# A rebuilt prologue in an attention and gated feed-forward layer: late weight splits, early scores, maxima 13 steps ahead

## What was changed

- The number of steps by which maxima run ahead is 13, not 16. The maxima of a pair end at its predecessor's step 2; their splitting, transposing and placing move from steps 0 to 4 of a pair to steps 3 to 5. The prologue takes 52 tiles of maxima, not 64, and the last sequence 12 more.
- In the prologue only the weights of queries, keys and values are split, the high part on ScalarE and the rest on VectorE. All other weights are split on GpSimd at step 36 of the first sequence, and the cell's start and the gate rows are made there as well.
- TensorE does the first 13 pieces of the prologue (to the second value projection), then starts the scores, and does one remaining piece behind each step of them. The buffers of these pieces are chosen so that they don't meet the scores'.
- The first sequence is loaded in two halves, and the bias columns ahead of the modulation weights and the weights; the memsets of the value buffers and of the operand stack are cut to the parts needed or moved; the broadcast of silu is made later, just ahead of the scores.

The diff is cut: new semaphores, and the lines of the gate rows, which move unchanged, are left out.

```diff
 STEPS = GROUPS * KT
+LEAD = 13
 BANKS = 3
...
 NORM1_APPLY = range(12, 16)
+PREPARE_POST = 36
...
         self.size = tuple(n)
+        self.places = [self.place(n) for n in range(len(self.plan))] if self.by_turns else []
...
     def of_steps(self):
-        free = [i for i in range(STEPS) if i % KT not in (2, 3)]
+        free = [i for i in range(STEPS) if i % KT not in (2, 4)]
         dense = [(n, k) for n, ks in self.POST + self.QKV + self.FFN for k in ks]
...
             if self.qkv or hp < GROUPS - 1:
-                plan.append((hp * KT + 3, "maxT", hp))
+                plan.append((hp * KT + 4, "maxT", hp))
         return sorted(plan)
+
+    def place(self, n):
+
+        if self.b >= 0 or n < BESIDE_SCORES:
+            return n % (1 + 2 * BANKS)
+        return (2 * BANKS, 0, BANKS + 1, BANKS + 2)[(n - BESIDE_SCORES) % (1 + BANKS)]
+
+    def place_before(self, n):
+
+        same = [m for m in range(n) if self.places[m] == self.places[n]]
+        return self.plan[same[-1]][1:] if same else None
...
                    ("mod_rows", range(4)), ("qk", range(4, 8)), ("maxT", [GROUPS - 1]))
+BESIDE_SCORES = 13
+FIRST_MAXT = STEPS - LEAD + KT + 2
 TAIL = planned(("norm", [0]), ("oT", range(4)), ("wo", range(4)), ("h2T", [0, 1]), ("gate", range(3)),
...
-    return ph.qkv or i < STEPS - 2 * KT
+    return ph.qkv or i < STEPS - LEAD
...
         raw = [(WQ, WO, gates.rearrange("p n l -> p (n l)")[:, 0:3 * DT * D]),
-               (WO, WX, o_tok.rearrange("p n d -> p (n d)")),
-               (WX, UC + 1, x1.rearrange("p n d -> p (n d)"))]
+               (WO, WX, x1.rearrange("p n d -> p (n d)")),
+               (WX, UC + 1, cell.rearrange("p t l -> p (t l)"))]
...
                 return scores[0]
-            n = sum(ph.order[name, k])
-            return turns[n % len(turns)] if ph.by_turns and name != "maxT" else aux
+            return turns[ph.places[sum(ph.order[name, k])]] if ph.by_turns else aux
...
-                hp, kt = divmod(i, KT)
-                slot = (hp + 2) % RING
+                hp, kt = divmod(i + LEAD, KT)
+                slot = hp % RING
                 m = 4 * i + n
                 h, kh = S_ORDER[n]
-                count = 4 * KT * (GROUPS * ph.b + 2) + m
                 if (kt, n) == (0, 0):
-                    pe.wait_ge(stack_in[slot], 16 * len(BLOCKS) * (2 * ph.b + (hp + 2) // RING + 1))
-
-                wait_past(pe, scores_used, freed(m, count))
+                    pe.wait_ge(stack_in[slot], 16 * len(BLOCKS) * (2 * ph.b + hp // RING + 1))
+
+                wait_past(pe, scores_used, freed(m, 4 * (STEPS * ph.b + LEAD) + m))
                 mm(scores[m % BANKS][:, :], q_of(slot, h)[0:STACK, kt * P:(kt + 1) * P],
...
                 n = [(a, c) for _, a, c in ph.plan].index((name, k))
-                by_turns = ph.by_turns
-                back = len(turns) if by_turns and name != "maxT" else 1
-                if (name, k) in ph.late[1:]:
-                    back = 2
-                if (name, k) in ph.beside[:1]:
+                back = 2 if (name, k) in ph.late[1:] else 1
+                if ph.by_turns and ph.place_before(n):
+                    wait_read(ph, *ph.place_before(n))
+                elif (name, k) in ph.beside[:1]:
                     pe.wait_ge(scores_used, 4 * STEPS * BATCH)
-                elif n >= back:
+                elif not ph.by_turns and n >= back:
...
             pe.wait_ge(mod_in, 16)
-            for _, name, k in before.plan:
+            for _, name, k in before.plan[:BESIDE_SCORES]:
                 if (name, k) == ("qk", 0):
+                    pe.wait_ge(w_split, 1)
+                if (name, k) == ("v", 0):
                     pe.wait_ge(w_split, 2)
-                if name == "maxT":
-                    break
                 fill(before, name, k)
-            pe.wait_ge(act_read, before.read("mod_rows", 3))
-            for i in range(STEPS - 2 * KT, STEPS):
+            wait_read(before, "qk", 3)
+            wait_read(before, "v", 1)
+            for i in range(STEPS - LEAD, STEPS):
                 for n in range(4):
                     max_scores(before, i, n)
-                if i == STEPS - KT + 1:
+                m = BESIDE_SCORES + i - (STEPS - LEAD)
+                if m < len(before.plan) - 1:
+                    _, name, k = before.plan[m]
+                    if (name, k) == ("mod_rows", 0):
+                        pe.wait_ge(silu_ready, 2)
+                    fill(before, name, k)
+                if i == FIRST_MAXT:
...
             run(cs_tanh[:, :, :], cs[:, :, :], ACT.Tanh, scale=0.5).then_inc(cs_tanhed, 1)
+            act.wait_ge(qkv_in, 16)
+            lo, hi, src = raw[0]
+            nc.scalar.copy(w_hi[:, lo:hi, :, :].rearrange("p u t d -> p (u t d)"), src).then_inc(w_rounded, 1)
             act.wait_ge(mod_seq, 1)
...
             def maximum(ph, i, n):
-                hp, kt = divmod(i, KT)
+                hp, kt = divmod(i + LEAD, KT)
                 m = 4 * i + n
                 h, kh = S_ORDER[n]
-                dve.wait_ge(scores_full, 4 * KT * (GROUPS * ph.b + 2) + m + 1)
+                dve.wait_ge(scores_full, 4 * (STEPS * ph.b + LEAD) + m + 1)
                 col = (TT * h + kt) * 2 + kh
...
                     hp, kt = divmod(i, KT)
-                    if kt < 3 and (ph.qkv or hp < GROUPS - 1):
-                        split_maxima(ph, hp, kt)
+                    of_next = ph.qkv or hp < GROUPS - 1
+                    if kt == 3 and of_next:
+                        split_maxima(ph, hp, 0)
+                    if kt == 4 and of_next:
+                        split_maxima(ph, hp, 2)
                     if maxima_run(ph, i):
...
                             maximum(ph, i, n)
+                    if kt == 3 and of_next:
+                        split_maxima(ph, hp, 1)
                     if i in ph.at:
...
                     if ph.qkv and i == 4:
-                        dve.wait_ge(xn_in, 16 * (ph.b + 2))
+                        dve.wait_ge(xn_in, 16 * (ph.b + 1))
                     if ph.qkv and 4 <= i < 8:
...
             dve.wait_ge(silu_seq, 1)
-            v.tensor_scalar(silu[:, :, :], silu[:, :, :], 0.5, None, ALU.mult).then_inc(silu_seq, 1)
-            dve.wait_ge(silu_seq, 2)
-            v.tensor_copy(silu_wide[:, :, :, :], silu[:, :, :].unsqueeze(3).to_broadcast(
-                [P, DT, BATCH, P])).then_inc(silu_ready, 1)
-            v.memset(v_next[:, :, :], 1.0)
-
-            dve.wait_ge(xn_in, 16)
+            v.tensor_scalar(silu[:, :, :], silu[:, :, :], 0.5, None, ALU.mult).then_inc(silu_ready, 1)
+            v.memset(v_heads(v_next, 0, KT)[:, :, :, DK:VW], 1.0)
+            v.memset(v_now[:, :, HEADS * VW:VPITCH], 1.0).then_inc(filled_once, 1)
+
             for th in range(2):
+                dve.wait_ge(first_xn_in[th], 16)
                 norm_stats(0, xn, list(range(4 * th, 4 * th + 4)))
                 norm_moments(0, 0, th)
+            dve.wait_ge(columns_in, 16)
+            v.tensor_scalar(cols[:, BQ, :], cols[:, BQ, :], SCALE, None, ALU.mult)
+            v.tensor_scalar(cols[:, BF:BI + 1, :], cols[:, BF:BI + 1, :], 0.5, None, ALU.mult).then_inc(biases_ready, 1)
             for th in range(2):
                 norm_apply(0, 0, xn, range(4 * th, 4 * th + 4))
-            v.memset(v_now[:, :, :], 1.0).then_inc(filled_once, 1)
-            dve.wait_ge(bias_in, 64)
-            v.tensor_scalar(cols[:, BQ, :], cols[:, BQ, :], SCALE, None, ALU.mult)
-            v.tensor_scalar(cols[:, BF:BI + 1, :], cols[:, BF:BI + 1, :], 0.5, None, ALU.mult).then_inc(biases_ready, 1)
+
+            def lower_half_of_weights(u1, u2):
+                lo, hi, src = raw[0]
+                part = src.rearrange("p (u n) -> p u n", u=hi - lo)[:, u1:u2].rearrange("p u n -> p (u n)")
+                high, low = (u[:, u1:u2, :, :].rearrange("p u t d -> p (u t d)") for u in (w_hi, w_lo))
+                dve.wait_ge(w_rounded, 1)
+                v.tensor_tensor(low, part, high.bitcast(F32), ALU.subtract).then_inc(w_split, 1)
...
-            for _, name, k in before.plan:
+            for _, name, k in before.plan[:BESIDE_SCORES]:
                 if name == "modT":
                     evacuate_modulation(k)
+                    lower_half_of_weights(WQ, WV)
                 if name == "hT":
                     split_half_tile(before, name, k)
+                if (name, k) == ("hT", 3):
+                    lower_half_of_weights(WV, WO)
+                if (name, k) == ("v", 0):
+                    dve.wait_ge(bias_in, 48)
                 if name == "v":
                     evacuate(before, "v", k)
-                if name == "qk" and k < 4:
+                if name == "qk":
                     split(before, k)
-            for et in range(DT):
-                v.tensor_copy(cell[:, et, :], cols[:, C0, et:et + 1].to_broadcast([P, L])).then_inc(cell_ready, 1)
-            for i in range(STEPS - 2 * KT, STEPS):
-                hp, kt = divmod(i, KT)
```

(132 more changed lines are left out.)

## What the kernel has to compute

```python
x = L0_attn_x                                  # 4 x 1024 x 256
mod = (_silu(L0_c) @ L0_wmod).reshape(L0_c.shape[0], 6, 1, -1)
sa, ca, ga, sb, cb, gb = (mod[:, 0], mod[:, 1], mod[:, 2], mod[:, 3], mod[:, 4], mod[:, 5])
ga = (2 * (ga >= 0) - 1) * jnp.maximum(jnp.abs(ga), 0.25)      # gb likewise
h = _layernorm(x, axis=-1) * (1 + ca) + sa
# attention: Q, K, V = h @ W.T + b, 16 heads of 16
scores = jnp.einsum('bhqd,bhkd->bhqk', Q, K) / jnp.sqrt(jnp.float32(dk))
combined = jax.nn.softmax(scores, axis=-1) * col_scale          # 0.5 for key 0, else 1
out = jnp.einsum('bhqk,bhkd->bhqd', combined, V)                # then @ Wo.T + bo
x = x + ga * attention
h = _layernorm(x, axis=-1) * (1 + cb) + sb
# feed-forward, a scan over the sequences; the cell starts at in_c
ft = jax.nn.sigmoid(xt @ wf.T + c @ uf.T + bf)
it = jax.nn.sigmoid(xt @ wi.T + c @ ui.T + bi)
gt = jnp.tanh(xt @ wc.T + c @ uc.T + bc)
c = ft * c + it * gt
x = x + gb * jnp.tanh(h @ wo.T + c @ uo.T + bo)
```

## Where the time went without the edit

| | before |
|---|---|
| median of 3 runs | 1147.41 us (1141.20 to 1151.91) |
| profiled execution, own time | 1154.1 us |
| its span | 1152.2 us |
| TensorE busy | 1053.1 us, 91% |
| VectorE busy | 881.5 us, 77% |
| ScalarE busy | 655.5 us, 57% |
| GpSimd busy | 285.6 us, 25% |
| mean granted clock of TensorE | 0.946 |

### One profiled run, no edit

How to read it: one execution, slowest core, us unless ns; L and a number is a source line. 1 busy time by engine, 2 the same in 40 slices (tenths; PEclk the granted TensorE clock), 3 DMA queues, 4 the chain that set the end, 5 groups by cost and what they waited for, 6 DMA issues and landing times.

```text
span 1152.2 us, 19700 instructions
## 1 busy us (share of the span) xinstructions
PE 1053.1 (91%) x5888; PEld 531.1 (46%) x5888; DVE 881.5 (77%) x1649; ACT 655.5 (57%) x1226; POOL 285.6 (25%) x224
## 2 busy tenths in 40 slices
PE   1798999999998999999799999999999999997793
PEld 1654344533344444555334445555444334554682
DVE  8669797888898988776569988776788997412557
ACT  0211587677774777665455776655666777565131
POOL 7276023100042341110223441110231002103226
PEclk9975799999998999999869999999999999999797
DMA  5364013211310241111301241111211110004005
GB/s 214 92 154 86 27 31 120 85 53 36 107 42 22 88 135 48 53 53 51 105 7 29 85 139 48 53 52 53 71 29 35 60 30 2 19 20 165 36 1 201
DMA packets 58157, 78.83 MB, mean 68 GB/s; under 512 B 20801, under 2 KB 39105, under 8 KB 57025
## 3 DMA queue, kind: packets, MB, share of 16 engines
q1 hardware_dynamic: 57856, 77.11, 21.8%
q10 hardware_dynamic: 192, 0.39, 0.2%
HBM read 44.97 MB, written 27.26 MB: 63 GB/s over the span
## 4 chain that ended last, share of the span: by engine, by line
PE 81%; DVE 11%; issue 3%; ACT 2%; POOL 1%; POOLq 0%; DMA 0%; DVEq 0%; ACTq 0%
PE acc L428 22%; PE scoresT L409 20%; PE scores L395 12%; PE aux L442 5%; DVE max_half L706 4%; PE aux L444 4%; PE aux L443 4%; ACT probs L605 2%; PE aux L452 2%; PE aux L461 2%; DVE xn L752 2%; PE aux L486 2%; PE aux L454 1%; PE aux L453 1%; PE scoresT L442 1%
## 5 line engine op out<-in xcount | busy, mean ns | idle before, releaser
L706 DVE TENSOR_REDUCE max_half<-scores 128x1 f32<-128x512 f32 x1024 | 644.6, 684 | 153.0 <-PE scores L395 151.2
L605 ACT ACTIVATE probs<-scoresT 128x512 f32<-128x512 f32 x1024 | 550.9, 597 | 247.4 <-PE scoresT L409 246.5
L395 PE MATMUL scores<-stack 48*128 48x512 f32 x1024 | 293.9, 451 | 18.0 <-DVE max_half L706 17.0
L409 PE MATMUL scoresT<-stack 51*128 51x512 f32 x1024 | 290.9, 504 | 15.2 <-ACT probs L605 9.0
L428 PE MATMUL acc<-probs,v_now 128*32 128x512 f32 x2048 | 283.1, 625 | 2.4 <-ACT probs L605 1.2
L409 PEld LDWEIGHTS scoresT<-stack 51*128 51x128 f32 x1024 | 114.3, 188 | 307.0 <-ACT probs L605 243.4
L395 PEld LDWEIGHTS scores<-stack 48*128 48x128 f32 x1024 | 150.4, 197 | 73.5 <-DVE max_half L706 64.6
L428 PEld LDWEIGHTS acc<-probs,v_now 128*32 128x32 f32 x2048 | 41.3, 109 | 79.5 <-issue 73.3
L658 ACT ACTIVATE gates<-aux,cols 128x512 f32<-128x512 f32 x35 | 24.1, 689 | 75.7 <-PE aux L444 75.7
L1021 POOL TENSOR_SCALAR f_hi<-whole 128x512 fp32r<-128x512 f32 x36 | 22.4, 623 | 175.2 <-ACT whole L636 118.7
L442 PE MATMUL aux<-f_hi,w_hi 128*128 128x512 f32 x122 | 53.9, 442 | 1.4 <-POOL cell_lo L1038 1.4
(11 more groups left out here) (191 smaller groups left out, 1136.9 us busy)
## 6 DMA issues: line engine op xcount, KB each, us to landing
stack<-halves SPq DMA_DIRECT2D x378, 64.0 KB, 2.7
halves<-parts SPq DMA_DIRECT2D x32, 512.0 KB, 2.8
xn<-in_x SPq DMA_DIRECT2D x4, 1024.0 KB, 6.1
x<-in_x SPq DMA_DIRECT2D x4, 1024.0 KB, 6.7
x_spill<-x SPq DMA_DIRECT2D x3, 1024.0 KB, 3.9
pre_spill<-attn SPq DMA_DIRECT2D x12, 256.0 KB, 2.0
stack<-pre_spill SPq DMA_DIRECT2D x3, 1024.0 KB, 6.8
probs<-x_spill SPq DMA_DIRECT2D x12, 256.0 KB, 6.2
```

The costliest lines, as they stand in the source:

```text
L395: mm(scores[m % BANKS][:, :], q_of(slot, h)[0:STACK, kt * P:(kt + 1) * P], k_of(slot, h)[0:STACK, kh * HALF:(kh + 1) * HALF], start=True, ...
L409: mm(scoresT[m % BANKS][:, :], k_of(slot, h)[0:ROWS, kt * P:(kt + 1) * P], q_of(slot, h)[0:ROWS, qh * HALF:(qh + 1) * HALF], start=True, s ...
L605: run(probs[:, i % 2, h, qh * HALF:(qh + 1) * HALF], scoresT[m % BANKS], ACT.Exp).then_inc(exp_done, 1)
L706: v.tensor_reduce(max_half[:, hp % 2, col:col + 1], scores[m % BANKS][:, :], AX.X, ALU.max).then_inc(scores_used, 1)
```

## On the chip

The edit cost 0.91% of the run time.

The changed kernel took 1158.70 us by the median of 12 executions (1151.37 to 1167.08), the kernel before 1148.41 us beside it (12 executions, 1141.20 to 1165.50). The ratio of the two is 1.0091, with a 95% interval of 1.0051 to 1.0130: slower by 10.3 us, where 1124 us had been forecast. Executions of one kernel scatter by over 1% here: medians are of all of them, while ratios and their intervals leave out those that lie over 1.5% above the fastest of the same kernel.

The account below looks back on a forecast made before the run. The prediction took the change to act on the serial chain before the first exponential. Its terms, -24 (earlier steps) + 3 (score products) + 1.5 (contention) - 4 (clock), gave -23.5 us: 1124 us, range 1111 to 1137.

Parts of the forecast that it names:

- Earlier projections and scores: Prologue: query and key projections begin at about 21 us, not 38.74; scores at about 43 us, not 66.4.
- The stretch of maxima takes 40 us, so steps start 24 us earlier: Prologue before the steps: 52 maxima instead of 64, stretch 40 us, not 42.2; steps start near 83 to 84, not 108.6.
- Denser work could keep the clock and give back 4 us: TensorE after the prologue, 16.4 us at clock 0.50: denser work gives back up to 8 us, 4 counted.
- The late block costs 1 or 2 us by contention: First phase: GpSimd's late weight splits and gate rows should hide, costing 1 or 2 us; 1.5 in the sum.
- Twelve score tiles come back in the last sequence, 3 us: Last phase: twelve score products come back, costing about 3 us on TensorE.
- The slower side: Steps: shorter lead or late block costs each of 32 head pairs 1 us, about 1156 us; slower by over 1%: 0.03.

## Review

### Why the prediction was wrong

The forecast was 1124 us, 23.5 us faster; measured were 1158.7 us, 10.3 us slower. The main cause is TensorE's clock in the steps, where TensorE is the limit: the changed kernel runs more of them at half clock (1.2 GHz), 20 us more in the two profiled executions and an estimated 41 us more by the medians. Its largest single stretch, 34.1 us, follows a pause of 3.46 us that the block moved to GpSimd brings about. With that block's gate rows kept away from VectorE's splitting of the maxima, the time fell to 1149.85 us, level with the kernel before (ratio 1.0000); with a pause of 3.91 us put back by VectorE alone it rose to 1160.95 us. The clock's other fall is at the end of the prologue. Without the pause and with the first maxima placed ahead of other transfers the kernel took 1151.38 us, and with 24 unused products added there, which keep the clock up, 1131.8 us.

Point by point:

- *Earlier projections and scores (projections at about 21 us, scores at about 43 us).* Right: 19.7 and 42.4 us. The normalisation took 2.66 us for all eight pieces without GpSimd's splits beside it. The Trainium skill, in "SBUF — State Buffer", section "Who interferes with whom", says that a VectorE instruction in a two-port mode, which copies and casts can enter, contends with GpSimd: whoever issues first gets the shared pair of ports for the whole instruction, and the other blocks fully. By that rule, a small copy that was issued behind a GpSimd instruction must end just after it; the trace agrees, since both copies at 242 us ended within 0.03 us of it.
- *The stretch of maxima takes 40 us, so steps start 24 us earlier.* Mis-sized: it took 49.5 us (42.4 to 91.9), and the first exponentials came 15.3 us earlier. At 0.60 us each VectorE needs 31 us for 52 tiles, but score products stood behind other pieces in TensorE's order, at half clock from 37 to 54 us, and 4.28 us at the end were the queue of issues: the two transfers that place the maxima stood behind twelve loads. With them issued first, the exponentials began at 88.4 us.
- *Denser work could keep the clock and give back 4 us.* This step failed, and with the wrong sign. The clock fell at 81.4 us, once only score products of 48 rows that wait for VectorE were left, and stayed down 16 us into the steps. In the kernel before it fell at 70.9 us just the same, but 37 of its 58 us lay before the first exponentials, where VectorE set the pace, and 21 us in the steps. Five kernels that were tried with nearly the same prologue had 25 to 68 us of this stretch in the steps. So a shorter prologue didn't take the half clock away, and it seems to uncover more of it; one profiled execution of each kernel doesn't show how much.
- *The late block costs 1 or 2 us by contention.* This is the term that turned the result. The contention itself is two copies of 0.17 us that took 1.85 and 2.20 us; the forecast counted such delays as they are, and not what the clock makes of the pause behind them. Pairs of heads 5 and 6, counted from 0, lost 15.4 us in place of the 1.5 us that it put in its sum; 3.46 us of them are the pause.
- *Twelve score tiles come back in the last sequence, 3 us.* Right in kind: 2.1 us. But they brought only some 3 to 5 us in the prologue, since with 16 steps of lead the queue's delay is hidden.
- *The slower side: 13 steps of lead or the late block cost each of 32 pairs 1 us, and the time is about 1156 us.* That 1156 us lie near the measured time is luck. The late block costs two pairs once, and not each pair something. The lead itself costs nothing in the steps: pairs were as long with 16 steps. The slots that were moved with it (the steps at which maxima are split, transposed and placed) do cost: with the old slots back, 25 pairs together were 6.2 us shorter, up to 1.1 us in one of them. The forecast's sum had no term for them.

The sum, with medians. Twelve executions of the changed kernel run from 1149.5 us at a mean clock of 0.948 to 1165.1 us at 0.927, that is from 119.5 to 170.1 us at half clock: 15.6 us for 50.6, so 0.31 us for each. The medians are 146.9 us at half clock after and 114.8 before (25 executions of another session; in 13 of a third the median was 128.9, which would lower the estimate below by 4.4 us). Before the first exponentials, where it costs little, lie 37 us of it in the kernel before (70.9 to 108.0) and 28 us in the changed one (17.1 and 11.3), if the profiled executions are typical. That leaves 119 against 78 us in the steps and the tail, 41 x 0.31 = 12.7 us. The kernel before has a pause that the changed one lacks: 2.19 us at 835 us, behind a copy that took 3.28 us beside GpSimd. Then: -15.3 (earlier start) + 2.1 (moved tiles) + 6.2 (slots) + 3.5 (the pause) - 2.2 (the pause that is gone) + 12.7 (clock) = +7.0 us, where +10.3 was measured. For the two profiled executions alone, with 107 against 87 us at half clock behind the first exponentials, the clock's term is 6.3 us and the sum +0.6 us, where their spans differ by -0.2. The clock's term in medians is an estimate, since only one execution of each kernel has its stretches on record; the two experiments with the pause and the one with added products measure its two sources directly.

The Trainium skill, in "TensorE: Matmul & The Clock Gate", section "What's actually happening", says: "the default state is throttled, and activity releases the throttle." The run with the added products agrees: they alone kept the clock at 1.00 to 88 us, and at 0.92 from there to 109 us, where it had been 0.50. Another run shows that a busy TensorE isn't always enough: with the gate rows between the splits it was busy for all of 53 us from 96 us on, and the clock stayed at 0.50.

### What to carry to other kernels

Before work is cut from a stretch in which TensorE runs at half clock but isn't the limit, look at how far that stretch runs on: if the clock doesn't recover sooner, more of it falls into work that TensorE does limit. Compare the granted clock of the same stage before and after, since the busy share is the same at either level. Work that is moved to an idle GpSimd should be timed against VectorE's small copies that others wait for: two waits of 2 us each made a pause of 3.5 us here and a loss of 15, and two waits on a semaphore that VectorE already raised took it away. And when an order of slots is changed along with a distance, each is worth a run of its own: here the distance was harmless and the slots cost 6 us.

### What the runs showed of the hardware

- Short pauses of TensorE in the steps had quite unequal consequences. After 2.19 us (before, at 835 us) and 2.88 us (with the lead and the slots of before, at 217 us) the clock was at half for 3.4 us; after 3.46 and 3.91 us for 34.1 us each time. Nothing tried lies between. But the length of a pause doesn't set the length of the stretch: the one ahead of the third sequence took 5.45 to 5.92 us in the eight profiled executions, and 6.8 to 27.3 us at half clock went with it; one of 3.57 us in the tail of before, at 1071.5 us, had 10.3 us; and stretches of 3.4 us also came without a pause of over 1.2 us (after, at 364.7 us).
- Work alone doesn't bring the clock back at once. With the gate rows between the splits TensorE was busy for all 53.00 us from 96 to 149 us and stayed at 0.50; with products of 48, 51 and 128 rows mixed as in every step. The stretch that began at 80 to 85 us lasted from 27 to 79 us in the profiled executions of nearly equal kernels, and this is the largest difference between them. Over executions the time goes with the time at half clock, 0.31 us for each, which makes up their scatter of over 1%.
- GpSimd instructions of one shape differ: 128x1024 with a multiplication and an addition takes 1.05 us, with a comparison or a maximum 3.63 to 3.65 us:

```profile
217.45 3.65 POOL L1115 TENSOR_SCALAR ga_bo<-mod_rows 128x1024 f32<-128x1024 f32 x1
221.18 1.05 POOL L1117 TENSOR_SCALAR ga_bo<-ga_bo 128x1024 f32<-128x1024 f32 x1
...
224.76 3.63 POOL L1121 TENSOR_SCALAR mod_rows<-mod_rows 128x1024 f32<-128x1024 f32 x1
```
